# First attention: the exponentials of every second step made head by head on ScalarE, from PSUM, with bias and accumulated sum

## The chip, the cores and the metric

One Trainium2 chip, all of its 8 cores. Each core takes 8 of the 64 batch entries and has every weight; the cores do not talk to each other. The time is device microseconds of the slowest core, and a kernel's time is the median over its runs. Engines are called PE (TensorE), DVE (VectorE), ACT (ScalarE), POOL (GpSimd) and SP (SyncE). The profile shows one execution on its slowest core, here core 7.

## The reference, cut to what matters

The program is four layers, each an attention on a context of 77 tokens and a feed-forward part. The change concerns the attention of the first layer: 16 heads of 8 columns, 128 queries and 77 keys for each batch entry, with the usual softmax.

```python
x = x + _L0_xattn_ref(_layernorm(x, axis=-1), ctx_1024, L0_xattn_Wq, L0_xattn_bq, L0_xattn_Wk, L0_xattn_bk, L0_xattn_Wv, L0_xattn_bv)
x = x + _L0_ffn_ref(_layernorm(x, axis=-1), ...)
...                                   # three more layers
def _softmax(x, axis=-1):
    return jax.nn.softmax(x, axis=axis)
```

So for each head the kernel needs scores, their largest value in each row, the exponential of score minus largest (times a scale), the sum of the exponentials, and their product with the values, divided by the sum. The division is done late here, on the product.

## The kernel before, in words

The whole program is one stream of steps for each engine, written out by hand; nothing is scheduled by a tool, and engines meet at semaphores alone. Phases 0 to 7 are the four attentions and the four feed-forward parts; the heads of a phase (its first loads of work) are mixed into the last steps of the one before it.

`attention()` is shared by phases 0, 2 and 6, as its layers 0, 1 and 3. In layer 0 a step is half a batch entry (`G = 2`, eight heads): step i = 2b + g, 16 steps, and 3 more in which the last ones drain. A step's work is spread over three steps:

- In step i PE makes the scores of all eight heads (`scores`, L252, four matmuls into two PSUM banks, `score`). There is one such pair of banks, so the next step's scores wait until these have been read (L247).
- In the same step DVE takes the row maxima (L628), then subtracts them and writes the differences to `probs` in SBUF (L639), with which the banks are free (semaphore `s_free`); ACT makes one exponential of all 616 columns of it in place (L467, semaphore `p_ready`).
- One step later DVE sums the exponentials (L534) and inverts the sums (L539). Two steps later PE transposes them (L294, two times four), ACT copies both halves out of PSUM (L434, L440), PE multiplies them with the values (L317), and ACT copies the product (L450). The dividing is done in `add_out` on DVE, after one more transpose on PE (L231).

Between these stand the projections for the coming batch entry: the transposed x (PE L208, copied by ACT L390), the keys (PE L210, DVE L480), the queries (PE L220, copied by ACT L398 in four instructions) and the values (PE L223, DVE L489).

What sets the order is therefore each engine's own list. PE in a step with g = 0: transposes, values, scores, transposed x, product, keys; with g = 1: transposes, queries, scores, product. ACT with g = 0: the two copies of transposes, x, product, exponential; with g = 1: the two copies, four copies of queries, product, exponential. In the last layer's attention (layer 3, `FUSED`) the exponential is already made the other way, four heads of 205 columns in a step, straight from PSUM (L463), after DVE has made the negated, scaled maxima (L637). There the scores' banks come free with `p_ready`.

Of the kernel before, what the change touches and what calls it, by code (L numbers as in the profile page):

```python
# [11 lines left out]
ACT = mybir.ActivationFunctionType  # L12
# [82 lines left out]
def attention(k, z, phase, me, prev, sb, sem):  # L95
    nc = k.nc
# [52 lines left out]
    probs = [sb(f"probs{i}", [S, 2, SL * NK]) for i in range(3 if layer == 1 else 2)]  # L149
    probs_t = sb("probs_t", [128, 2, 512])  # L150
    peak, total = sb("peak", [S, HG]), sb("total", [S, HG])
    FUSED = layer == 3
    minus_peak = sb("minus_peak", [S, HG]) if FUSED else None
    recip = [sb(f"recip{i}", [S, HEADS if layer == 0 else HG]) for i in range(2 if layer == 0 else 1)]
    ybias = sb("ybias", [128, 128]) if layer == 1 else None
    score = k.psum[:, 0:2, :]
# [80 lines left out]
    def scores(pe, b, g, n):  # L237
        par = b % 2
        for i in map(TURNS.index, NEEDED[g]):

            pe.wait_ge(w_free[i % 2], before(b - 1, i) + 1)
        if n == 0:
            take(pe, 0)
            take(pe, 1)
        else:

            pe.wait_ge(*((p_ready, n) if FUSED else (s_free, FREED * n)))  # L247
        if layer == 0:

            for r in range(2):  # L250
                j = 2 * g + r
                last = nc.tensor.matmul(score[:, r, 0:SL * C], q_t[par][:, j * S:(j + 1) * S], k_t[par][:, :], start=True, stop=True)  # L252
        elif layer == 1:

            for c in range(SL):
                ch = g * SL + c
                last = nc.tensor.matmul(score[:, c // 2, c % 2 * 2 * C:(c % 2 + 1) * 2 * C], q_t[par][:, ch * S:(ch + 1) * S],
                                        k_t[par][:, ch * 2 * C:(ch + 1) * 2 * C], start=True, stop=True)
        else:
            if layer == 3:  # L260
                if n == 0:
                    pe.wait_ge(k.row_ready, 3)
                for r in range(2):

                    slots = score[:, r, 0:SL * NK].rearrange("p (s n) -> p s n", n=NK)
                    nc.tensor.matmul(slots[:, :, 0:C], k.ones16[:, :], k.mrow[:, b * C:(b + 1) * C].unsqueeze(1).to_broadcast([128, SL, C]),
                                     start=True, stop=False, skip_group_check=True)
            for c in range(SL):
                ch = g * SL + c
                for r in range(2):  # L270
                    rows = slice(64 * r, 64 * r + 64)
                    last = nc.tensor.matmul(score[:, r, c * NK:(c + 1) * NK], q_t[par][rows, ch * S:(ch + 1) * S],  # L272
                                            k_t[par][rows, ch * NK:(ch + 1) * NK],
                                            start=layer != 3, stop=True, skip_group_check=layer == 3)
        last.then_inc(s_full, 1)
# [146 lines left out]
    def scalar_step(act, i):  # L422
# [32 lines left out]
        if b < NB:  # L455
            p = probs[i % len(probs)][:, :, :]

            act.wait_ge(shifted, i + 1)
            if FUSED:

                for h in range(HG):
                    r, c = divmod(h, SL)
                    last = nc.scalar.activation(p[:, r, c * NK:(c + 1) * NK], score[:, r, c * NK:(c + 1) * NK], ACT.Exp,  # L463
                                                bias=minus_peak[:, h:h + 1], scale=SCALE, accum_out=total[:, h:h + 1])
                last.then_inc(p_ready, 1)
            else:
                nc.scalar.activation(p, p, ACT.Exp, scale=SCALE).then_inc(p_ready, 1)  # L467
# [56 lines left out]
    def heads_of(x, n):  # L524
        return x.rearrange("p r (s n) -> p r s n", n=n)

    def sums(dve, b, g, n, part):

        p = heads_of(probs[(n - 1) % len(probs)][:, :, :], NK)
        if part == 0 and FUSED:  # L530
            return
        if part == 0:
            dve.wait_ge(p_ready, n)
# [1 line left out]
        elif part == 1:  # L535

            over = recip[(b if g > 0 else b - 1) % 2][:, (g - 1) % G * HG:((g - 1) % G + 1) * HG] if layer == 0 else recip[0][:, :]
            dve.wait_ge(*((p_ready, n) if FUSED else (total_done, n)))
            nc.vector.reciprocal(over, total[:, :]).then_inc(recip_done, 1)  # L539
        elif layer != 0:  # L540
            dve.wait_ge(recip_done, n)
            nc.vector.tensor_tensor(p, p, recip[0][:, :].rearrange("p (r s) -> p r s", r=2).unsqueeze(3).to_broadcast([S, 2, SL, NK]),  # L542
                                    ALU.mult).then_inc(p_normed, 1)
# [41 lines left out]
    def vector_step(dve, i):  # L585
# [47 lines left out]
        if guest:  # L633
            guest.vector(dve, i, 3)
        dve.wait_ge(peak_done, FREED * (i + 1))
        if FUSED:
            nc.vector.tensor_scalar(minus_peak[:, :], peak[:, :], -SCALE, None, ALU.mult).then_inc(shifted, 1)  # L637
        else:
            nc.vector.tensor_tensor(heads_of(p, NK), heads_of(raw, NK),  # L639
# [45 lines left out]
    me.heads, me.steps = LN + 1 + len(AHEAD), G * NB + 3  # L685
    me.head = dict(tensor=tensor_head, scalar=scalar_head, vector=vector_head, gpsimd=gpsimd_head)
    me.step = dict(tensor=tensor_step, scalar=scalar_step, vector=vector_step, gpsimd=gpsimd_step)
    freed = (p_ready, G * NB) if FUSED else (s_free, FREED * G * NB)
    me.released = {0: [freed], 1: [freed], 2: [(t0_free, G * NB)], 3: [(t1_free, G * NB)], 4: [(o_ready, G * NB)],
                   6: [(w_free[0], turns.total[0])], 7: [(w_free[1], turns.total[1])]}  # L690
    if layer != 0:
# [1377 lines left out]
```

## Time and profile before

| | |
|---|---|
| median of 3 runs | 811.03 us (809.21 to 812.82) |
| profiled execution, its own time | 808.94 us |
| its span, slowest core (core 7) | 807.4 us; the cores 802.2 to 807.4 us |
| mean granted PE clock of the cores | 0.959 to 0.968 |
| busy: PE, DVE, ACT, POOL | 714.0 (88%), 484.6 (60%), 385.1 (48%), 129.5 us (16%) |
| first attention | from some 8 us to some 85 us of the span; its even stretch from 22 to 68 us |

Busy shares are over the whole span, in which the stages differ; what a change in the first attention is worth is read from that stage. PE's matmuls overlap, so its busy time is not its load at its fastest. In the timeline a row is one instruction or several in a row of one kind: start, time from the first's start to the last's end, engine, line, what it writes and reads, how many, and in brackets how long the engine had been idle and who ended that. Durations are as seen from outside: neighbours on ACT and on DVE overlap a little, so the start-to-start distance is often shorter than the duration.

### The profile page before, as it was taken

How to read it: one execution, taken by the hardware profiler on the slowest of the kernel's cores; microseconds unless marked ns; L12 is line 12 of the kernel's file. 1: busy time of each engine (PE TensorE's matmuls, PEld its weight loads, DVE VectorE, ACT ScalarE, POOL GpSimd, SP SyncE). 2: the span in 40 equal slices, each digit the busy share in tenths (PEclk: the TensorE clock that was granted, in tenths of full speed). 3: DMA queues.
4: the chain of work that ended last, by engine and by line, in shares of the span. 5: the costliest groups of instructions: out<-in, count | busy, mean ns of one | idle time of the engine just before them, and what ended most of it. 6: DMA issues, size and time to landing. Idle time of an engine off the chain costs nothing.

```text
span 807.4 us, 18389 instructions; the slowest of 8 cores (802.2 to 807.4 us)
## 1 busy us (share of the span) xinstructions
PE 714.0 (88%) x5769; PEld 601.3 (74%) x5769; DVE 484.6 (60%) x1385; ACT 385.1 (48%) x982; POOL 129.5 (16%) x214
## 2 busy tenths in 40 slices
PE   4998999889999899999999996988999898888733
PEld 2776999777887799998887874776777766766612
DVE  2897467798888476663434335743454665665552
ACT  2676333265656322224333423445877766666400
POOL 3210242200000122210000015620001111110100
PEclk9999799999999999999999998998999999999965
DMA  8920000000000110000000000000000000000000
GB/s 209 334 101 2 2 1 2 2 1 2 1 2 2 47 60 1 3 1 2 2 1 2 1 1 1 2 1 0 2 1 2 1 1 9 1 1 9 1 7 6
DMA packets 4373, 16.72 MB, mean 21 GB/s; under 512 B 684, under 2 KB 3309, under 8 KB 3514
## 3 DMA queue, kind: packets, MB, share of 16 engines
q1 hardware_dynamic: 4138, 15.48, 5.9%
q8 instruction: 51, 0.84, 0.4%
q14 instruction: 40, 0.33, 0.1%
q10 hardware_dynamic: 144, 0.08, 0.1%
HBM read 15.03 MB, written 0.52 MB: 19 GB/s over the span
## 4 chain that ended last, share of the span: by engine, by line
PE 68%; DVE 11%; issue 11%; ACT 5%; POOL 2%; DVEq 1%; DMA 0%; POOLq 0%; ACTq 0%
PE banks L1096 8%; PE banks L294 5%; PE banks L1108 4%; PE banks L234 4%; PE banks L773 4%; PE banks L816 3%; PE banks L216 3%; PE banks L272 3%; PE banks L223 3%; PE banks L220 2%; PE banks L317 2%; PE banks L1307 2%; PE banks L321 2%; PE banks L793 2%; PE banks L252 2%
## 5 line engine op out<-in xcount | busy, mean ns | idle before, releaser
L1096 PE MATMUL banks<-part_xn_t,w 128*128 128x128 f32 x768 | 103.9, 280 | 0.3 <-DVE part_h L1195 0.3
L1096 PEld LDWEIGHTS banks<-part_xn_t,w 128*128 128x128 f32 x768 | 95.5, 196 | 1.2 <-issue 1.2
L64 POOL TENSOR_SCALAR rstd<-moments 128x1 f32<-128x1 f32 x64 | 12.2, 190 | 470.6 <-DVE moments L58 470.3
L1108 PE MATMUL banks<-w,part_h 128*128 128x128 f32 x512 | 74.7, 279 | 0.1
L294 PE MATMUL banks<-constants,part_probs 128*77 128x128 f32 (+1 forms) x512 | 74.0, 281 | 0.2 <-issue 0.2
L294 PEld LDWEIGHTS banks<-constants,part_probs 128*77 128x77 f32 (+1 forms) x512 | 61.8, 151 | 9.6 <-issue 7.7
L628 DVE TENSOR_REDUCE part_peak<-banks 128x4 f32<-128x820 f32 (+1 forms) x48 | 44.9, 936 | 34.7 <-PE banks L272 28.7
L1108 PEld LDWEIGHTS banks<-w,part_h 128*128 128x128 f32 x512 | 64.8, 192 | 1.0 <-issue 0.2
L987 POOL TENSOR_TENSOR r_ex<-constants,r_shifted 128x8 f32<-128x8 f32 (+1 forms) x24 | 50.0, 2082 | 77.8 <-DVE r_shifted L983 77.8
L1208 DVE SCALAR_TENSOR_TENSOR x_all<-banks,part_gates,x_all 128x128 f32<-128x128 f32 x128 | 44.4, 346 | 21.9 <-PE banks L1108 16.8
L463 ACT ACTIVATE part_probs<-banks,part_minus_peak 128x205 f32<-128x205 f32 x128 | 53.3, 433 | 3.3 <-DVE part_minus_peak L637 3.2
L1159 ACT ACTIVATE part_silu<-banks 128x256 f32<-128x256 f32 x64 | 24.5, 383 | 52.4 <-PE banks L1096 46.0
L434 ACT ACTIVATE part_probs_t<-banks 77x512 f32<-77x512 f32 x64 | 37.9, 592 | 21.4 <-PE banks L294 21.2
L542 DVE TENSOR_TENSOR part_probs<-part_probs,part_recip 128x820 f32<-128x820 f32 (+1 forms) x48 | 45.0, 938 | 3.4
L440 ACT ACTIVATE part_probs_t<-banks 77x512 f32<-77x512 f32 (+1 forms) x64 | 38.0, 594 | 6.4 <-PE banks L294 6.4
L66 POOL TENSOR_TENSOR rstd<-rstd,constants 128x1 f32<-128x1 f32 x64 | 36.7, 573 | 10.1 <-POOL rstd L64 0.9
L816 PEld LDWEIGHTS banks<-v,part_probs_t 78*128 78x128 f32 x256 | 32.2, 192 | 7.4 <-issue 7.4
L450 ACT ACTIVATE w<-banks 128x256 f32<-128x256 f32 x32 | 12.3, 385 | 42.8 <-PE banks L322 42.8
L272 PE MATMUL banks<-part_k_t,part_q_t 64*128 64x205 f32 x256 | 32.5, 373 | 0.0
L816 PE MATMUL banks<-v,part_probs_t 78*128 78x65 f32 x256 | 32.2, 269 | 0.0
L216 PE MATMUL banks<-kv,w 128*128 128x205 f32 x128 | 30.0, 358 | 0.7 <-DVE x_all L1416 0.7
L1195 DVE TENSOR_TENSOR part_h<-banks,part_silu 128x256 f32<-128x256 f32 x64 | 26.9, 421 | 6.1 <-ACT part_silu L1159 5.2
(236 smaller groups left out, 1558.0 us busy)
## 6 DMA issues: line engine op xcount, KB each, us to landing
w<-in_w SPq DMA_DIRECT2D x1, 3076.0 KB, 24.1
w<-in_w SPq DMA_DIRECT2D x1, 2064.0 KB, 12.3
w<-in_w SPq DMA_DIRECT2D x1, 2060.0 KB, 14.7
w<-in_w SPq DMA_DIRECT2D x1, 2049.5 KB, 28.8
w<-in_w SPq DMA_DIRECT2D x1, 2049.0 KB, 9.2
w<-in_w SPq DMA_DIRECT2D x1, 1160.0 KB, 30.5
x_all<-in_x SPq DMA_DIRECT2D x4, 128.0 KB, 7.4
out_x<-x_all SPq DMA_DIRECT2D x4, 128.0 KB, 1.7
```

The lines of the kernel that those rows point to most:

```text
L216: last = nc.tensor.matmul(bank[:, j * NK:(j + 1) * NK], wk[:, ch * 128:(ch + 1) * 128], keys, start=True, stop=True)
L272: last = nc.tensor.matmul(score[:, r, c * NK:(c + 1) * NK], q_t[par][rows, ch * S:(ch + 1) * S], k_t[par][rows, ch * NK:(ch + 1) * NK], st ...
L294: last = nc.tensor.transpose(pt[part][0:height, j * 128:(j + 1) * 128], p[:, r, keys], k.ident)
L440: nc.scalar.activation(probs_t[0:height, 1, :], pt[1][0:height, :], ACT.Copy).then_inc(t1_free, 1)
L463: last = nc.scalar.activation(p[:, r, c * NK:(c + 1) * NK], score[:, r, c * NK:(c + 1) * NK], ACT.Exp, bias=minus_peak[:, h:h + 1], scale= ...
L542: nc.vector.tensor_tensor(p, p, recip[0][:, :].rearrange("p (r s) -> p r s", r=2).unsqueeze(3).to_broadcast([S, 2, SL, NK]), ALU.mult).the ...
L628: nc.vector.tensor_reduce(peak[:, :].rearrange("p (r s) -> p r s", r=2), heads_of(raw, NK), AX, ALU.max).then_inc(peak_done, 1)
L816: last = nc.tensor.matmul(pv[:, r, c * VD:(c + 1) * VD], probs_t[gg][:, r, c * S:(c + 1) * S], v[vp][:, gg * HG + 2 * c + r, :], start=Tru ...
L987: self.nc.gpsimd.tensor_tensor(self.ex, self.k.euler[:, 0:1].to_broadcast([128, self.e]), self.shifted, ALU.pow).then_inc(self.r.ex_ready, 1)
L1096: last = nc.tensor.matmul(up[n % UPS][:, j * 128:(j + 1) * 128], w_in[:, col:col + 128], xn_t[b % 2][:, :], start=True, stop=True)
L1108: last = nc.tensor.matmul(down[m % 2][:, i * 128:(i + 1) * 128], h[m % 4][:, (2 * i + c) * 128:(2 * i + c + 1) * 128], w_out[:, (u * PER + ...
L1208: nc.vector.scalar_tensor_tensor(out=row, in0=down[m % 2][:, i * 128:(i + 1) * 128], scalar=gates[bb % 2][:, e:e + 1], in1=row, op0=ALU.mu ...
```

## The change

In layer 0 the steps with g = 1 (every second one, eight of the 16) are made as in the last layer; those with g = 0 stay. In such a step DVE, after the maxima, makes only the negated, scaled maxima (128x8) and neither writes differences nor sums later. ACT makes eight exponentials of 77 columns each, from the PSUM banks, with the negated maximum as bias, and has each instruction's sum accumulated into a column of a new tile `total_fused`. The banks come free only with the last of the eight: the scores of the next step (g = 0) wait for `p_ready` instead of `s_free`. The reciprocal waits for `p_ready` and reads `total_fused`. Layers 1 and 3 compute as before.

```diff
-    FUSED = layer == 3
+    FUSED = {0: (1,), 1: (), 3: (0, 1, 2, 3)}[layer]
     minus_peak = sb("minus_peak", [S, HG]) if FUSED else None
+    total_of = [total, sb("total_fused", [S, HG]) if FUSED and layer == 0 else total]
...
-            pe.wait_ge(*((p_ready, n) if FUSED else (s_free, FREED * n)))
+            pe.wait_ge(*((p_ready, n) if layer != 1 and (g - 1) % G in FUSED else (s_free, FREED * n)))
...
-            if FUSED:
+            if g in FUSED:
+                raw = p if layer == 1 else score
                 for h in range(HG):
                     r, c = divmod(h, SL)
-                    last = nc.scalar.activation(p[:, r, c * NK:(c + 1) * NK], score[:, r, c * NK:(c + 1) * NK], ACT.Exp,
-                                                bias=minus_peak[:, h:h + 1], scale=SCALE, accum_out=total[:, h:h + 1])
+                    last = nc.scalar.activation(p[:, r, c * NK:(c + 1) * NK], raw[:, r, c * NK:(c + 1) * NK], ACT.Exp,
+                                                bias=minus_peak[:, h:h + 1], scale=SCALE, accum_out=total_of[1][:, h:h + 1])
                 last.then_inc(p_ready, 1)
...
+    def summed(n):
+        return sum(i % G not in FUSED for i in range(n))
...
-        if part == 0 and FUSED:
+        fused = (g - 1) % G in FUSED
+        if part == 0 and fused:
             return
...
-            dve.wait_ge(*((p_ready, n) if FUSED else (total_done, n)))
-            nc.vector.reciprocal(over, total[:, :]).then_inc(recip_done, 1)
+            dve.wait_ge(*((p_ready, n) if fused else (total_done, summed(n))))
+            nc.vector.reciprocal(over, total_of[fused][:, :]).then_inc(recip_done, 1)
...
-        if FUSED:
+        if g in FUSED:
             nc.vector.tensor_scalar(minus_peak[:, :], peak[:, :], -SCALE, None, ALU.mult).then_inc(shifted, 1)
```

The changed file has a few more lines, so L252 is L253 in it, L294 is L295, L317 is L318, L434, L440 and L450 are L435, L441 and L451, L463 and L467 are L465 and L469, and on DVE L534, L539, L628, L637 and L639 are L541, L546, L635, L644 and L646.

ACT, from the copies of transposes of a step with g = 1 to the copies two steps later, in the kernel before (`part_probs_t` is the transposes' copy, `part_o_t` the product's, `part_probs` the exponentials):

```order
L434 ACTIVATE part_probs_t<-banks 77x512
L440 ACTIVATE part_probs_t<-banks 77x512
L398 ACTIVATE part_q_t<-banks,w 32x128 x4
L450 ACTIVATE part_o_t<-banks 64x128
L467 ACTIVATE part_probs<-part_probs 128x616
L434 ACTIVATE part_probs_t<-banks 77x512
L440 ACTIVATE part_probs_t<-banks 77x512
```

And the same stretch of ACT in the changed kernel:

```order
L435 ACTIVATE part_probs_t<-banks 77x512
L441 ACTIVATE part_probs_t<-banks 77x512
L399 ACTIVATE part_q_t<-banks,w 32x128 x4
L451 ACTIVATE part_o_t<-banks 64x128
L465 ACTIVATE part_probs,part_total_fused<-banks,part_minus_peak 128x77 x8
L435 ACTIVATE part_probs_t<-banks 77x512
L441 ACTIVATE part_probs_t<-banks 77x512
```

One instruction of 616 columns has become eight of 77, in the same place of ACT's list; everything behind it is as it was.

DVE, from the maxima of a step with g = 1 through the following step with g = 0, before (`part_total` holds sums, `part_recip` their inverses):

```order
L628 TENSOR_REDUCE part_peak<-banks 128x8
L639 TENSOR_TENSOR part_probs<-banks,part_peak 128x616
L534 TENSOR_REDUCE part_total<-part_probs 128x8
L539 RECIPROCAL part_recip<-part_total 128x8
L72 TENSOR_SCALAR xn<-x_all,moments,rstd 128x128
L515 TENSOR_TENSOR part_y<-banks,part_recip 128x64 x2
L522 TENSOR_TENSOR x_all<-x_all,part_y 128x128
L489 TENSOR_TENSOR part_v<-banks,bias_rows 77x16x8
L628 TENSOR_REDUCE part_peak<-banks 128x8
L639 TENSOR_TENSOR part_probs<-banks,part_peak 128x616
L534 TENSOR_REDUCE part_total<-part_probs 128x8
L539 RECIPROCAL part_recip<-part_total 128x8
```

And in the changed kernel:

```order
L635 TENSOR_REDUCE part_peak<-banks 128x8
L644 TENSOR_SCALAR part_minus_peak<-part_peak 128x8
L541 TENSOR_REDUCE part_total<-part_probs 128x8
L546 RECIPROCAL part_recip<-part_total 128x8
L72 TENSOR_SCALAR xn<-x_all,moments,rstd 128x128
L517 TENSOR_TENSOR part_y<-banks,part_recip 128x64 x2
L524 TENSOR_TENSOR x_all<-x_all,part_y 128x128
L491 TENSOR_TENSOR part_v<-banks,bias_rows 77x16x8
L635 TENSOR_REDUCE part_peak<-banks 128x8
L646 TENSOR_TENSOR part_probs<-banks,part_peak 128x616
L546 RECIPROCAL part_recip<-part_total_fused 128x8
```

The subtraction of the step with g = 1 has become the small `part_minus_peak`, and the sum that stood behind the following step's subtraction is gone; the reciprocal there reads `part_total_fused`.

PE, around the scores of a step with g = 0, with the semaphores that each row waits for, before:

```order
L223 MATMUL banks<-w,ctx_t 77x128 [waits part0_w1_free]
L252 MATMUL banks<-part_k_t,part_q_t 128x308 [waits part0_w1_free,part0_w0_free,part0_s_free]
L252 MATMUL banks<-part_k_t,part_q_t 128x308
L208 MATMUL banks<-constants,xn 128x128 [waits part0_w0_free,xn_ready]
L317 MATMUL banks<-part_probs_t,part_v 32x128 [waits part0_t0_free,part0_t1_free,part0_o_ready]
L317 MATMUL banks<-part_probs_t,part_v 32x128 x7
```

And in the changed kernel:

```order
L224 MATMUL banks<-w,ctx_t 77x128 [waits part0_w1_free]
L253 MATMUL banks<-part_k_t,part_q_t 128x308 [waits part0_w1_free,part0_w0_free,part0_p_ready]
L253 MATMUL banks<-part_k_t,part_q_t 128x308
L209 MATMUL banks<-constants,xn 128x128 [waits part0_w0_free,xn_ready]
L318 MATMUL banks<-part_probs_t,part_v 32x128 [waits part0_t0_free,part0_t1_free,part0_o_ready]
L318 MATMUL banks<-part_probs_t,part_v 32x128 x7
```

The order is the same, and only the wait of the scores has gone from `part0_s_free` (DVE's subtraction) to `part0_p_ready` (ACT's last exponential); behind it on PE stand the transposed x, the product and the keys.

## Rows read from the trace of the kernel before

**Rows 1.** The page, chain that ended last: shares by engine

```profile
PE 68%; DVE 11%; issue 11%; ACT 5%; POOL 2%; DVEq 1%; DMA 0%; POOLq 0%; ACTq 0%
```

**Rows 2.** Windows: length, PE, PEld, DVE, ACT, POOL busy us (count), PEclk, DMA share, GB/s

```profile
22.12:68.26 46.14, 44.50 (x384) 33.69 (x385) 41.39 (x94) 34.16 (x79) 7.20 (x16) 1.00 0.51 177
```

**Rows 3.** Timeline of PE: start, time us, line, out<-in, shapes, count [idle before]

```profile
29.95 1.20 PE L252 MATMUL banks<-part_k_t,part_q_t 128*128 128x308 f32 x4
...
34.03 1.20 PE L252 MATMUL banks<-part_k_t,part_q_t 128*128 128x308 f32 x4
...
45.61 1.20 PE L252 MATMUL banks<-part_k_t,part_q_t 128*128 128x308 f32 x4
...
49.27 1.20 PE L252 MATMUL banks<-part_k_t,part_q_t 128*128 128x308 f32 x4
```

**Rows 4.** Timeline of DVE, maxima and subtraction of one step

```profile
31.52 0.79 DVE L628 TENSOR_REDUCE part_peak<-banks 128x8 f32<-128x616 f32 x1
32.41 0.80 DVE L639 TENSOR_TENSOR part_probs<-banks,part_peak 128x616 f32<-128x616 f32 x1
```

**Rows 5.** Timeline of ACT, from an exponential to the next product copy

```profile
33.31 0.72 ACT L467 ACTIVATE part_probs<-part_probs 128x616 f32<-128x616 f32 x1 [0.23 <-DVE part_probs L639]
...
36.41 0.27 ACT L450 ACTIVATE part_o_t<-banks 64x128 f32<-64x128 f32 x1
```

**Rows 6.** Timeline of ACT in the last attention: four heads of 205 columns

```profile
644.19 0.43 ACT L463 ACTIVATE part_probs<-banks,part_minus_peak 128x205 f32<-128x205 f32 x1
644.52 0.19 ACT L463 ACTIVATION_READ_ACCUMULATOR part_probs<-banks,part_minus_peak 128x1 f32 x1
...
645.74 0.22 ACT L463 ACTIVATION_READ_ACCUMULATOR part_probs<-banks,part_minus_peak 128x1 f32 x1
645.83 0.59 ACT L434 ACTIVATE part_probs_t<-banks 77x512 f32<-77x512 f32 x1
```

**Rows 7.** Groups by line and form, whole span: busy us, mean ns

```profile
L463 ACT ACTIVATE part_probs<-banks,part_minus_peak 128x205 f32<-128x205 f32 x128 | 53.3, 433 | 3.3 <-DVE part_minus_peak L637 3.2
...
L463 ACT ACTIVATION_READ_ACCUMULATOR part_probs<-banks,part_minus_peak 128x1 f32 x128 | 26.6, 208 | 0.0
...
L403 ACT ACTIVATE part_q_t<-banks,w 128x128 f32<-128x128 f32 x64 | 18.3, 370 | 11.5 <-PE banks L220 11.5
...
L637 DVE TENSOR_SCALAR part_minus_peak<-part_peak 128x4 f32<-128x4 f32 x32 | 6.8, 214 | 2.3
```

**Rows 8.** Timeline of ACT, then PE: a product that waited for ACT

```profile
72.69 0.59 ACT L440 ACTIVATE part_probs_t<-banks 77x512 f32<-77x512 f32 x1
...
73.53 1.07 PE L317 MATMUL banks<-part_probs_t,part_v 77*32 77x128 f32 x16 [0.58 <-ACT part_probs_t L440]
```

**Rows 9.** Timeline of PE, then DVE: the first steps

```profile
17.77 2.39 PE L252 MATMUL banks<-part_k_t,part_q_t 128*128 128x308 f32 x4 [0.35 <-DVE part_probs L639]
...
22.12 1.28 PE L252 MATMUL banks<-part_k_t,part_q_t 128*128 128x308 f32 x4 [0.20 <-DVE part_probs L639]
...
20.27 0.80 DVE L628 TENSOR_REDUCE part_peak<-banks 128x8 f32<-128x616 f32 x1 [1.72 <-PE banks L252]
```

**Rows 10.** Timeline of PE, then ACT: the last two steps

```profile
68.26 1.21 PE L252 MATMUL banks<-part_k_t,part_q_t 128*128 128x308 f32 x4
...
74.99 0.72 ACT L467 ACTIVATE part_probs<-part_probs 128x616 f32<-128x616 f32 x1
75.72 1.28 ACT L1138 ACT_TABLE_LOAD   x1
```

**Rows 11.** Timeline of PE: two idle stretches; windows behind them

```profile
78.60 1.17 PE L317 MATMUL banks<-part_probs_t,part_v 77*32 77x128 f32 x16 [2.60 <-ACT part_probs_t L440]
...
695.76 0.52 PE L1745 MATMUL banks<-constants,part_hq 128*128 128x128 f32 x3 [2.07 <-DVE part_hq L1526]
...
80.00:84.00 4.00, 3.06 (x20) 2.70 (x21) 0.39 (x2) 1.32 (x3) 1.65 (x1) 0.50 0.00 0
...
696.00:700.00 4.00, 4.00 (x42) 3.55 (x42) 1.74 (x3) 2.84 (x8) 0.00 (x0) 1.00 0.02 4
```

More of the change, by code:

```diff
@@ L687, in attention @@
     me.step = dict(tensor=tensor_step, scalar=scalar_step, vector=vector_step, gpsimd=gpsimd_step)
-    freed = (p_ready, G * NB) if FUSED else (s_free, FREED * G * NB)
+    freed = (p_ready, G * NB) if G - 1 in FUSED and layer != 1 else (s_free, FREED * G * NB)
     me.released = {0: [freed], 1: [freed], 2: [(t0_free, G * NB)], 3: [(t1_free, G * NB)], 4: [(o_ready, G * NB)],
```

## The prediction

> **What bounds the kernel now.** I read the chain of waits first. Its shares by engine say PE 68%, DVE 11%, ACT 5% [rows 1]: mostly the work stands in line for PE. That is an average, so the next view is the first attention by itself, in its even stretch from the scores of step 2 to those of step 14, six pairs of steps. It takes 46.14 us, 46.14 / 6 = 7.69 us a pair, and PE is busy for 44.50 of them, 96%, at a granted clock of 1.00, the 2.4 GHz level; DVE is busy for 41.39 and ACT for 34.16 [rows 2]. So PE sets the pace, DVE is close behind, and ACT has 2 us to spare in a pair. The timelines then show the loop that hides behind this: the scores have one pair of banks, so scores, maxima, whatever empties the banks, and the next scores follow one another. Before, the emptying is DVE's subtraction: 1.20 for the scores [rows 3], 0.11 until DVE starts, 0.89 to the start of the subtraction and 0.80 for it [rows 4], 3.0 us, less than half a pair (3.85). The loop has slack, and PE bounds.
>
> **What the change removes and adds.** In each pair DVE loses one subtraction of 0.80 [rows 4] and one sum of the same columns, and gets a small negation, 0.21 [rows 7]. DVE is not the bound, so I count that as nothing; PE's work is untouched.
>
> ACT loses one exponential of 0.72 us [rows 5] and gets eight, each with a read of the accumulator. The trace has no head of 77 columns, but the last attention has 205. There four heads take from 644.19 to 645.83, 0.41 each, and the last read ends 0.13 after the next instruction starts (645.74 + 0.22) [rows 6]. For the columns I compare two instructions that both have a bias from memory: 433 ns at 205 columns and 370 at 128 [rows 7], 0.82 ns a column. A head of 77 is 128 columns shorter, 0.105 us: 0.41 - 0.105 = 0.305. Eight heads keep ACT for 8 x 0.305 = 2.44 us, and the semaphore comes after 2.44 + 0.13 = 2.57. The bounds: if the read hid wholly behind the next head, the distance would be that from head to read, 0.33 [rows 6] less 0.105, about 0.22; if the distance did not shrink with the columns, 0.41. I take 0.305, as the rows closest in kind give it.
>
> **What that does to the loop.** The banks are now freed by the last of the eight, and ACT does these last in its list for the step. Count from the moment that they are done, T = 0, in one pair:
>
> - PE wakes 0.25 later (ACT's copy ends at 72.69 + 0.59, the product waiting for it starts at 73.53 [rows 8]), and the scores of the step with g = 0 take 1.20: 1.45.
> - DVE starts 0.11 later (17.77 + 2.39 = 20.16, maxima at 20.27 [rows 9]), subtraction 0.89 after that, done in 0.80, and ACT starts 0.10 later (32.41 + 0.80, exponential at 33.31 [rows 4, 5]): 3.35.
> - From that exponential ACT works through its list, two copies of transposes and four of queries, to the product's copy of the next step: 33.31 to 36.41, 3.10 [rows 5]: 6.45.
> - PE meanwhile: from scores to scores of g = 1 takes 3.66 (45.61 to 49.27) to 4.08 (29.95 to 34.03) [rows 3], so these start at 3.91 to 4.33, take 1.20, the product behind them 1.07 [rows 8], and its copy can start some 0.1 later: 6.29 to 6.71. The copy therefore starts at 6.45 to 6.71 and takes 0.27 [rows 5]: 6.72 to 6.98. DVE's negated maxima are ready for ACT at 5.11 to 5.53 + 0.11 + 0.89 + 0.21 + 0.10 = 6.42 to 6.84, in time.
> - The eight: 9.29 to 9.55.
>
> I take 9.35, near the lower end, because the slower spacing on PE holds waits for DVE and ACT that should shrink when DVE has less to do. So a pair goes from 7.69 to 9.35, 1.66 more. ACT, which had room on average, becomes the bound because it, PE and DVE no longer work beside each other but in one ring: PE stands still from 3.91 + (7.69 - 3.66) = 7.94 to 9.35 + 0.25 = 9.60.
>
> **The sum.** There are eight such steps. The first: DVE's maxima of step 1 start at 20.27; + 0.89 + 0.21 + 0.10 + 2.57 + 0.25 = 24.29 for the scores of step 2, which stood at 22.12 [rows 9]: 2.2 later. The next six pairs, to the scores of step 14 at 68.26: 6 x 1.66 = 10.0. The last: step 15's exponential started at 74.99 right behind the product's copy and let ACT load its next table at 75.72, after 0.73 [rows 10]; the eight hold ACT for 2.44 at the same place: 1.7. Together 2.2 + 10.0 + 1.7 = 13.9 us. Nothing takes it back: the feed-forward part behind it starts with that table load and needs every batch entry's result in turn. The profiled execution took 808.94, with a span of 807.4; it would take 822.8. It lies 2.1 below the median of the runs shown, 811.03, so I set the sum on the median: 824.9 us.
>
> **The rivals.**
> The fixed part rules: a head costs 0.41 although it has 77 columns. For it: the read of the accumulator, 208 ns [rows 7], does not depend on columns. Against: two widths of instruction with a bias do differ by column. The eight then take 8 x 0.41 + 0.13 = 3.41, 0.84 more, eight times: 831.6.
>
> PE's clock falls: PE now stands still for 1.66 us in each pair. For it: after 2.60 us of idle time the rows show 0.50, the 1.2 GHz level, in the window behind it. Against: after 2.07 us the clock was still 1.00 in the window behind [rows 11], and 1.66 is less. The scores then take 2.39 as at the start [rows 9] instead of 1.20, in seven steps, 7 x 1.19 = 8.3 more: 833.2. The first pause, 22 to 24.3, is the longest, so a single such fall is likelier than seven.
>
> The read hides: the heads follow at 0.22, so the eight take 8 x 0.22 + 0.13 = 1.89, 0.68 less, eight times 5.4: 819.5. Against it: at 205 columns the next head starts 0.09 after the read does, not before it [rows 6]. The Trainium skill, page "ScalarE: Activation LUTs", section "What ACT_TABLE_LOAD costs", counts an instruction with a pointer bias as about 280 ns + 0.833 ns a column with some 93 ns of overlap between neighbours; for 205 columns that is 451 ns against 433 in this trace, and for 77 columns it is, as an estimate from that page, 344 - 93 = 251 ns from head to head with no term for a read, 2.1 us for the eight and 821 for the whole.
>
> Not slower: ACT simply has the room. For it: ACT is busy for 34.16 / 6 = 5.69 of 7.69 us a pair; less 0.72 and plus 2.44 it would be 7.41, still below, and PE, busy for 44.50 of 46.14, would stay the bound; with DVE out of the way PE's 1.64 us of idle time could close, 809.4. Against it: the ring. All but the eight takes 6.72, so it pays only if the eight take under 7.69 - 6.72 = 0.97, 0.12 a head, and the accumulator's read alone is 208 ns.
>
> **How the numbers follow.** My forecast 0.62, the unshrunk head 0.10, the clock 0.12, the hidden read 0.12, not slower 0.04. The range reaches down to the hidden read, 819.5, and up to 832.5, past the unshrunk head and close to the clock in all seven pairs; outside it lie the last rival, part of the clock's and the ends of the others, under 0.2 together. About 0.5%, 4 us, is what a measurement of this kernel can tell from no change: slower than 815.1 is 0.94, within 0.04 and faster 0.02.
>
> **What would show it.** In the changed profile: heads of 77 columns some 0.305 apart; the scores of step 2 near 24.3; scores of g = 0 some 9.35 apart, with PE waiting for ACT's exponentials right before them; DVE idle for some 3 us of a pair; granted clock 1.00 through the stretch; and from the feed-forward part on the same work, some 14 us later. The prediction is wrong if the pairs still take about 7.7 us, if PE doesn't wait for ACT there, or if the later phases differ by more than 2 us.

## The result and the profile after

The changed kernel takes 831.38 us in the median, against 810.82 for the kernel before on the same chip; the ratio is 1.0252, 95% interval 1.0233 to 1.0271. It is slower, by 20.6 us, where 13.9 were forecast: the time lies 6.5 above the forecast and inside the range. (One of the changed kernel's four executions, and some in most later series, were slowed on the cores of one die, whatever the kernel: the median here still counts that one and is 830.55 without it, while the ratio and all that follows leave such executions out.) The profiled execution took 829.88, with a span of 828.3 on core 0; the cores lie between 824.5 and 828.3.

Shares of the chain that ended last, after, by engine and its first lines, to set beside [rows 1]:

```profile
PE 65%; issue 11%; DVE 11%; ACT 9%; POOL 2%; DVEq 1%; DMA 0%; ACTq 0%; POOLq 0%
PE banks L1103 8%; ACT part_probs L465 4%; PE banks L295 4%; PE banks L1115 4%; PE banks L235 4%; PE banks L780 4%; PE banks L823 3%; PE banks L217 3%; PE banks L273 3%; PE banks L224 3%; PE banks L221 2%; PE banks L253 2%; PE banks L764 2%; PE banks L1314 2%; PE banks L322 2%
```

ACT went from 5% to 9%, and the new exponentials (L465) are the second line of the chain. Who waited for that line, in us and times:

```profile
  PE banks L253: 11.5, 7
```

That is the scores of seven steps, 1.9 us at the first and 1.5 to 1.6 at each of the others. The timeline of PE shows them, with the idle time before each row in brackets; the scores of g = 0 stand at 46.47 and 55.81:

```profile
46.47 1.27 PE L253 MATMUL banks<-part_k_t,part_q_t 128*128 128x308 f32 x4 [1.62 <-ACT part_probs L465]
...
55.81 1.27 PE L253 MATMUL banks<-part_k_t,part_q_t 128*128 128x308 f32 x4 [1.61 <-ACT part_probs L465]
```

A pair takes 9.3 us (37.16 to 83.64 for five, 9.30 each), 7.69 before [rows 2]. What PE waits for, on ACT:

```profile
43.77 0.33 ACT L465 ACTIVATE part_probs<-banks,part_minus_peak 128x77 f32<-128x77 f32 x1
43.99 0.19 ACT L465 ACTIVATION_READ_ACCUMULATOR part_probs<-banks,part_minus_peak 128x1 f32 x1
44.08 0.32 ACT L465 ACTIVATE part_probs<-banks,part_minus_peak 128x77 f32<-128x77 f32 x1
...
46.09 0.23 ACT L465 ACTIVATION_READ_ACCUMULATOR part_probs<-banks,part_minus_peak 128x1 f32 x1
46.18 0.60 ACT L435 ACTIVATE part_probs_t<-banks 77x512 f32<-77x512 f32 x1
```

The eight keep ACT from 43.77 to 46.18, 2.41 us, 0.301 a head; the last read ends at 46.32, and PE starts at 46.47.

To see where the 20.9 us between the two spans arise, ACT's table loads serve as marks, as each stands where one part of the program ends: ahead of the first attention, behind it, in the second attention, and behind that. After, core 0:

```profile
8.60 1.28 ACT L391 ACT_TABLE_LOAD   x1 [8.60 <-PE banks L209]
92.96 1.28 ACT L1145 ACT_TABLE_LOAD   x1
179.88 1.28 ACT L469 ACT_TABLE_LOAD   x1 [1.26 <-DVE part_probs L646]
295.36 1.28 ACT L1166 ACT_TABLE_LOAD   x1 [1.39 <-PE banks L1103]
```

The kernel before, core 7, its second load being that of [rows 10]:

```profile
9.02 1.28 ACT L390 ACT_TABLE_LOAD   x1 [9.02 <-PE banks L208]
...
162.21 1.28 ACT L467 ACT_TABLE_LOAD   x1 [1.25 <-DVE part_probs L639]
274.98 1.28 ACT L1159 ACT_TABLE_LOAD   x1 [0.47 <-PE banks L1096]
```

| stretch, from load to load | before, core 7 | after, core 0 | | medians of 8 cores |
|---|---|---|---|---|
| to the first load | 9.02 | 8.60 | -0.42 | |
| A: first attention | 66.70 | 84.36 | +17.66 | 66.72, 83.70 |
| B: first feed-forward, start of the second attention | 86.49 | 86.92 | +0.43 | 85.28, 86.88 |
| C: second attention and its hand-over | 112.77 | 115.48 | +2.71 | 111.25, 115.43 |
| the rest, to the end of the span | 532.42 | 532.94 | +0.52 | |

The forecast knew A alone, with 13.9. Two things came on top: 3 to 4 us in A, and 3 us in B and C, whose code is unchanged. By the medians of the cores B and C grew by more, 1.6 and 4.2: the core that was slowest before, 7, is one on which they were long already (86.49 and 112.77, against 82.71 and 111.26 on core 0). Both things show PE at half rate. Here is the first pair after, PE's scores of steps 2, 3 and 4:

```profile
23.72 2.39 PE L253 MATMUL banks<-part_k_t,part_q_t 128*128 128x308 f32 x4 [1.86 <-ACT part_probs L465]
...
30.75 2.26 PE L253 MATMUL banks<-part_k_t,part_q_t 128*128 128x308 f32 x4
...
37.16 1.27 PE L253 MATMUL banks<-part_k_t,part_q_t 128*128 128x308 f32 x4 [1.61 <-ACT part_probs L465]
```

And a window over the first of them, then one from core 1 (columns as in [rows 2]):

```profile
23.00:26.00 3.00, 2.28 (x5) 1.40 (x5) 0.00 (x0) 1.51 (x6) 0.00 (x0) 1.00 0.99 294
26.50:32.00 5.50, 5.50 (x29) 4.50 (x26) 2.17 (x6) 3.03 (x7) 0.74 (x2) 0.50 1.03 308
```

The same four matmuls take 2.39 and 2.26 instead of 1.27 and 1.20: the 1.2 GHz level. The first pair lasts 13.44 us, the later ones 9.3. The granted clock, last but two in a window's row, says 1.00 all the same on core 0, but 0.50 on core 1, as on five others. On all eight cores the scores of step 3 took 1.96 to 2.26, and the first pair 12.2 to 13.5. Before, the scores of step 2 took 1.28 behind a pause of 0.20 [rows 9].

### The profile page after: what moved, and what is told of

Read it like the earlier page. It is cut to its first block, busy times and chain, and to the rows that moved or that the text cites. A ratio compares the mean times of both kernels' runs of the same rounds, so it can differ in the third digit from the quotient of the medians.

```text
span 828.3 us, 18493 instructions; the slowest of 8 cores (824.5 to 828.3 us)
## 1 busy us (share of the span) xinstructions
PE 724.7 (87%) x5769; PEld 609.9 (74%) x5769; DVE 474.2 (57%) x1377; ACT 398.6 (48%) x1102; POOL 129.5 (16%) x214
## 4 chain that ended last, share of the span: by engine, by line
PE 65%; issue 11%; DVE 11%; ACT 9%; POOL 2%; DVEq 1%; DMA 0%; ACTq 0%; POOLq 0%
PE banks L1103 8%; ACT part_probs L465 4%; PE banks L295 4%; PE banks L1115 4%; PE banks L235 4%; PE banks L780 4%; PE banks L823 3%; PE banks L217 3%; PE banks L273 3%; PE banks L224 3%; PE banks L221 2%; PE banks L253 2%; PE banks L764 2%; PE banks L1314 2%; PE banks L322 2%
## 5 line engine op out<-in xcount | busy, mean ns | idle before, releaser
L64 POOL TENSOR_SCALAR rstd<-moments 128x1 f32<-128x1 f32 x64 | 12.2, 190 | 487.6 <-DVE moments L58 487.4
L635 DVE TENSOR_REDUCE part_peak<-banks 128x4 f32<-128x820 f32 (+1 forms) x48 | 45.0, 938 | 57.9 <-PE banks L253 29.8
L295 PE MATMUL banks<-constants,part_probs 128*77 128x128 f32 (+1 forms) x512 | 76.1, 286 | 0.2 <-issue 0.2
L465 ACT ACTIVATE part_probs<-banks,part_minus_peak 128x205 f32<-128x205 f32 (+1 forms) x192 | 73.0, 399 | 4.1 <-DVE part_minus_peak L644 3.8
L295 PEld LDWEIGHTS banks<-constants,part_probs 128*77 128x77 f32 (+1 forms) x512 | 63.5, 154 | 9.7 <-issue 7.8
L435 ACT ACTIVATE part_probs_t<-banks 77x512 f32<-77x512 f32 x64 | 37.9, 592 | 21.5 <-PE banks L295 21.5
L441 ACT ACTIVATE part_probs_t<-banks 77x512 f32<-77x512 f32 (+1 forms) x64 | 38.1, 596 | 8.0 <-PE banks L295 7.9
L465 ACT ACTIVATION_READ_ACCUMULATOR part_probs<-banks,part_minus_peak 128x1 f32 x192 | 40.3, 210 | 0.0
L253 PE MATMUL banks<-part_k_t,part_q_t 128*128 128x308 f32 x64 | 24.4, 511 | 13.2 <-ACT part_probs L465 11.5
L451 ACT ACTIVATE w<-banks 128x256 f32<-128x256 f32 x32 | 12.3, 383 | 43.2 <-PE banks L323 43.2
```

What stands on the lines that cost most here:

```text
L295: last = nc.tensor.transpose(pt[part][0:height, j * 128:(j + 1) * 128], p[:, r, keys], k.ident)
L441: nc.scalar.activation(probs_t[0:height, 1, :], pt[1][0:height, :], ACT.Copy).then_inc(t1_free, 1)
L465: last = nc.scalar.activation(p[:, r, c * NK:(c + 1) * NK], raw[:, r, c * NK:(c + 1) * NK], ACT.Exp, bias=minus_peak[:, h:h + 1], scale=SC ...
L635: nc.vector.tensor_reduce(peak[:, :].rearrange("p (r s) -> p r s", r=2), heads_of(raw, NK), AX, ALU.max).then_inc(peak_done, 1)
```

## Experiments

**The wait alone.** The theory (the ring) is that the time goes because the banks are freed at the end of eight instructions that stand last in ACT's list; a rival is that the wait on ACT costs by itself. In the kernel before, only the wait was moved, run twice:

```diff
-            pe.wait_ge(*((p_ready, n) if FUSED else (s_free, FREED * n)))
+            pe.wait_ge(*((p_ready, n) if FUSED or (layer == 0 and g == 0) else (s_free, FREED * n)))
```

> The kernel before with one part of the change alone: the scores of every step with g = 0 wait for the last exponential instead of the subtraction; the exponential is still one instruction of 616 columns. Theory of the ring (the wait costs only because the eight instructions make scores, maxima, ACT's list and the exponentials longer together than PE's 7.69 us a pair): all but the exponentials took 6.72 to 6.98 us, plus 0.72 is 7.44 to 7.70, so nothing: 810 to 813 us. Rival, the wait is the price whatever stands behind it: 0.1 + 0.72 + 0.1 us later eight times, 818 us.

812.04 us, a single time, so once more:

> Once more the kernel before with only the scores' wait moved, behind each odd step, from VectorE's subtraction to ScalarE's exponential (one instruction as before). Ring theory: the wait alone costs under 0.3 us in each pair, pairs 7.7 to 8.0 us, 810 to 813 us. Rival (the wait is what costs): pairs over 8.5 us, 818 us and more.

Ratio 1.0026, interval 1.0009 to 1.0043: some 2 us. Pairs of 7.7 us, PE's scores of g = 0 without any idle time before them:

```profile
45.49 1.27 PE L252 MATMUL banks<-part_k_t,part_q_t 128*128 128x308 f32 x4
...
53.15 1.27 PE L252 MATMUL banks<-part_k_t,part_q_t 128*128 128x308 f32 x4
```

The rival falls: by itself the wait costs some 2 us, and the rest only with the eight in front of it.

**Banks or ACT's load.** Here DVE subtracts in all steps and frees the banks as before, and the eight read the differences in SBUF (bias zero):

```diff
-            pe.wait_ge(*((p_ready, n) if layer != 1 and (g - 1) % G in FUSED else (s_free, FREED * n)))
+            pe.wait_ge(*((p_ready, n) if layer == 3 and (g - 1) % G in FUSED else (s_free, FREED * n)))
...
-                raw = p if layer == 1 else score
+                raw = p if KEPT else score
...
-                                                bias=minus_peak[:, h:h + 1], scale=SCALE, accum_out=total_of[1][:, h:h + 1])
+                                                bias=zero[:, :] if KEPT else minus_peak[:, h:h + 1], scale=SCALE, accum_out=total_of[1][:, h:h + 1])
...
-        if g in FUSED:
+        if g in FUSED and not KEPT:
```

> The changed kernel with the other part alone: in steps with g = 1 ACT makes eight instructions of 77 columns with accumulated sums and a bias from memory (a tile of zeros), but DVE still subtracts into SBUF and frees the banks, and the scores wait for the subtraction as before. ACT has the same work as in the changed kernel. Ring: ACT needs 7.4 us of the 7.69 us a pair and nothing holds PE, so pairs stay near 7.7 and only the last step's 1.7 remains: 811 to 814 us. Rival, ACT's load itself is the price: pairs of 9.3 us again, 829 us or more.

Both theories missed: ratio 1.0398 (1.0309 to 1.0488), 843.1 to 848.3 us, slower than the changed kernel; stretch A 97.5 us. PE, from the scores of one step with g = 0 to those of the next:

```profile
46.23 1.20 PE L255 MATMUL banks<-part_k_t,part_q_t 128*128 128x308 f32 x4
...
49.98 1.92 PE L320 MATMUL banks<-part_probs_t,part_v 77*32 77x128 f32 x16 [2.15 <-ACT part_probs_t L443]
...
54.47 2.19 PE L255 MATMUL banks<-part_k_t,part_q_t 128*128 128x308 f32 x4
...
58.99 1.20 PE L255 MATMUL banks<-part_k_t,part_q_t 128*128 128x308 f32 x4
```

And ACT, the end of the eight and what stood behind them:

```profile
48.44 0.19 ACT L469 ACTIVATION_READ_ACCUMULATOR part_probs<-part_probs,part_zero 128x1 f32 x1
48.65 0.59 ACT L437 ACTIVATE part_probs_t<-banks 77x512 f32<-77x512 f32 x1
```

The scores come at once (46.23), but the next product needs the copies of transposes, and these stand behind the eight in ACT's list. The pause of 1.6 us ahead of the scores has become one of 2.15 ahead of the product, and behind this one PE runs at half rate (product 1.92 instead of 1.07, scores 2.19 instead of 1.20). So the eight are tied to PE in two ways, by the banks and by ACT's order. To part order from load, one more: as above, but ACT issues the eight of an odd step (`heads`) in the step behind it, after both copies.

```diff
+        if layer == 0 and g == 0 and i >= 2:
+            heads(act, i - 1)
         in_slot(b, g, 1, evacuate_act)
...
-        if b < NB:
+        if b < NB and not (layer == 0 and g == 1):
```

> As in the kernel with the subtraction kept, the eight exponentials read SBUF with a bias of zero, and the banks are released by VectorE's subtraction. But ScalarE now issues the eight of an odd step only in the step behind it, after both copies of the turned exponentials (they are not needed before the step after that). List theory: what made that kernel slow was that the copies stood behind the eight in ScalarE's order, so TensorE's product waited for them and paused long enough to lose its rate; with the eight behind the copies the pairs fall back to 7.7 to 8.1 us, 811 to 817 us. Load rival: the 2 us more that ScalarE works in each pair cost by themselves, wherever they stand: pairs of 9.3 us and more, 829 us and over.

Ratio 1.0087 (1.0057 to 1.0116), 816.7 to 818.0 us: 25 us faster for the same instructions in another order. On the slowest core (6) all scores from step 3 on take 1.20, so PE keeps 2.4 GHz. But the pairs take some 8.45, between the two expectations:

```profile
51.61 1.20 PE L255 MATMUL banks<-part_k_t,part_q_t 128*128 128x308 f32 x4
...
58.91 1.07 PE L297 MATMUL banks<-constants,part_probs 128*77 128x128 f32 x8 [0.53 <-ACT part_probs L432]
...
60.04 1.20 PE L255 MATMUL banks<-part_k_t,part_q_t 128*128 128x308 f32 x4
```

```profile
51.61:60.04 8.43, 7.62 (x67) 5.65 (x66) 6.03 (x14) 7.62 (x29) 0.70 (x2) 1.00 0.01 3
```

The window over this pair, the second piece, has PE and ACT busy 7.62 of 8.43 us each, and the transposes now wait for the eight (0.53). Of the changed kernel's 1.6 us a pair this version still pays 0.76 (8.45 - 7.69), 0.53 of it in that wait; the rest went with the two ties. Whether a place for the eight that nothing waits for would cost nothing was not tried. Its time also holds two more table loads of 1.28 us, since the last eight now fall behind the feed-forward part's first function.

**The size of the eight.** Without the accumulated sum (DVE sums as before):

```diff
-                                                bias=minus_peak[:, h:h + 1], scale=SCALE, accum_out=total_of[1][:, h:h + 1])
+                                                bias=minus_peak[:, h:h + 1], scale=SCALE, **({} if layer == 0 else dict(accum_out=total_of[1][:, h:h + 1])))
```

> The changed kernel without the accumulated sums: eight exponentials with bias from PSUM, and DVE sums them as before. Ring: the distance from head to head falls from 0.30 to 0.22 us, the eight from 2.54 to some 1.87, 0.67 less eight times: pairs of 8.6 us, 826 us. Rival, the read of the accumulator is hidden or DVE's added sum takes its place: no difference, 831 us.

818.5 and 821.0 us, less than the ring alone gives. ACT's eight on core 0, then PE's scores of two steps with g = 0 on core 4:

```profile
39.64 1.83 ACT L465 ACTIVATE part_probs<-banks,part_minus_peak 128x77 f32<-128x77 f32 x8
41.31 0.62 ACT L435 ACTIVATE part_probs_t<-banks 77x512 f32<-77x512 f32 x1
```

```profile
49.47 1.27 PE L253 MATMUL banks<-part_k_t,part_q_t 128*128 128x308 f32 x4 [0.88 <-ACT part_probs L465]
...
58.02 1.27 PE L253 MATMUL banks<-part_k_t,part_q_t 128*128 128x308 f32 x4 [0.88 <-ACT part_probs L465]
```

The eight take 1.67 instead of 2.41, so the reads cost 0.092 a head, and a pair follows one for one: 8.55, 0.75 less. Stretch A is 9.0 shorter than in the changed kernel; eight times 0.74 is 5.9 of it, and with the shorter first pause (1.13 us on core 0) the slow first pair went too on five of the eight cores (8.81 us on core 4). Leaving out heads 4 to 7 in the odd steps from the third on gives another point:

```diff
-                for h in range(HG):
+                for h in range(HG if layer == 3 or i == 1 else 4):
```

> The changed kernel in which steps 3, 5, ... 15 make the exponentials of four of the eight heads only (the others are left out; step 1 makes all). Ring: four times 0.30 less in each of seven steps, pairs of 9.30 - 1.20 = 8.10 us, 8.4 us less, 823 us. Rival, the eight are mostly hidden and something else holds PE: less than 3 us less, 828 us or more.

Ratio 1.0119 (1.0098 to 1.014), 818.2 to 820.6 us; pairs 8.09 (31.88 to 39.97), where the ring says 9.30 - 4 x 0.301 = 8.10:

```profile
31.88 1.27 PE L253 MATMUL banks<-part_k_t,part_q_t 128*128 128x308 f32 x4 [0.38 <-ACT part_probs L465]
...
39.97 1.27 PE L253 MATMUL banks<-part_k_t,part_q_t 128*128 128x308 f32 x4 [0.35 <-ACT part_probs L465]
```

Three lengths of the eight, 1.2, 1.67 and 2.41 us, give pairs of 8.09, 8.55 and 9.30. That is the ring, as a line of slope one.

**The slow first pair.** Three kernels ask whether 3 to 4 us of stretch A are the pause ahead of step 2's scores, with PE at half rate behind it. First: step 1 stays as before, the other odd steps change.

```diff
+    fuses = lambda i: i % G in FUSED and (layer != 0 or i > 1)
...
-            if g in FUSED:
+            if fuses(i):
...
```

> The changed kernel with step 1 as in the kernel before; steps 3, 5, ... 15 are changed. Theory of the cold start (besides the ring, PE's matmuls stay at the low clock until 33 us because PE stands still at 22 us, before its clock had risen): the 1.6 us at the start and 3.9 us in the first pair go, 826 us, and four matmuls of the scores of step 2 take 1.2 to 1.3 us, not 2.39. Rival, only the ring: 1.6 us go, 830 us. Rival, each of the eight steps costs the same: 20.6 / 8 = 2.6 go, 829 us.

Then only step 1 changes (`i == 1` in place of `i > 1`):

> The kernel before with step 1 alone changed. Cold start: the 1.6 us of the first step and 3.9 us of low clock behind it come, 816 us, and PE's matmuls stay at the low rate until some 33 us. Only the ring: 1.6 us, 812.5 us. Each step alike: 2.6 us, 813.5 us.

And the changed kernel with eight spare products (matmuls of 128 columns whose results are overwritten; each shows as two instructions) in that one pause:

```diff
+        if layer == 0 and i == 2:
+            filler(pe, 8, 5)
         if layer == 0 and b < NB:
             scores(pe, b, g, i)
```

> The changed kernel with eight idle matmuls (the identity with itself, into a bank that is not used then) ahead of the scores of step 2, so that PE does not stand still there. Cold start: PE's clock rises near 22 us as before, and 3.9 us of the first pair go, 827.5 us. Rival, the first pair is longer because of its waits and not of the clock: no difference, 831 us, or up to 1 us more for the added work.

Measured, in this order: 823.8 and 826.2 us; ratio 1.0063 (1.0046 to 1.008), so 5.1 us for a single step; and 825.8, a single time. PE's scores of steps 2 and 4 with step 1 plain:

```profile
22.25 1.71 PE L254 MATMUL banks<-part_k_t,part_q_t 128*128 128x308 f32 x4
...
31.96 1.27 PE L254 MATMUL banks<-part_k_t,part_q_t 128*128 128x308 f32 x4 [1.61 <-ACT part_probs L466]
```

Of steps 2 and 3 with only step 1 changed (core 2, one of those on which the fall came):

```profile
24.02 2.39 PE L254 MATMUL banks<-part_k_t,part_q_t 128*128 128x308 f32 x4 [2.81 <-ACT part_probs L466]
...
31.05 2.26 PE L254 MATMUL banks<-part_k_t,part_q_t 128*128 128x308 f32 x4
```

The fall is not certain. Of the same steps on core 0 of the same execution, behind a pause as long as the changed kernel's:

```profile
23.45 1.28 PE L254 MATMUL banks<-part_k_t,part_q_t 128*128 128x308 f32 x4 [1.85 <-ACT part_probs L466]
...
27.15 1.20 PE L254 MATMUL banks<-part_k_t,part_q_t 128*128 128x308 f32 x4
```

Stretch A is 68.2 on the two cores without it (0 and 4), 1.5 above before, and 70.3 to 72.6 on the six others.

And of steps 2 to 4 with the pause filled (the L345 row is the filling):

```profile
21.80 1.95 PE L345 MATMUL banks<-constants 128*128 128x128 f32 x16
...
24.13 1.27 PE L253 MATMUL banks<-part_k_t,part_q_t 128*128 128x308 f32 x4 [0.39 <-ACT part_probs L471]
27.82 1.20 PE L253 MATMUL banks<-part_k_t,part_q_t 128*128 128x308 f32 x4
...
33.40 1.27 PE L253 MATMUL banks<-part_k_t,part_q_t 128*128 128x308 f32 x4 [1.61 <-ACT part_probs L471]
```

Filled, the first pair falls from 13.44 to 9.27 us (24.13 to 33.40) although the scores come no earlier. Stretch A is in the median 78.74 with step 1 plain, 12.0 above before, where the forecast's own terms without that pair give 2.2 + 5 x 1.66 + 1.7 = 12.2; 81.49 with the pause filled, 14.8 above; and 83.70 in the changed kernel, 17.0 above. Filled, the two cores without any fall (4 and 7) take 80.18, 13.5 above; on the six others the rate fell behind a later pause of 1.6 us. The cause of the slow first pair is settled: it is PE's rate behind the first pause.

**The pauses at the hand-overs.** Now the 3 us in B and C. In the changed kernel, spare products also fill the pause of 4.45 us at the end of the first attention and those of about 1 us around the end of the second (seven more, ahead of an output projection there, are not shown):

```diff
+        if layer == 0 and i == G * NB:
+            pe.wait_ge(o_ready, i - 2)
+            filler(pe, 18, 4)
+        if layer == 1 and i >= G * NB - 1:
+            pe.wait_ge(o_ready, i - 2)
+            filler(pe, 9, 4)
         if i >= 2:
             value_product(pe, b, g, i)
```

> The changed kernel with spare products on TensorE (results overwritten) in the pause ahead of the scores of step 2, in the 4.45 us pause of the first attention's hand-over, and in the pauses of about 1 us around the second attention's last steps. Clock theory: what the 20.9 us hold beyond the ring (six pairs, start and last step: 13.5) is TensorE at half rate behind these pauses; filled, the first pair comes to 9.3 us, the stretches of both hand-overs run at full rate, and the time falls by 5 at the start, 2 to 4 at the first hand-over and 1 to 3 at the second, to 819 to 823 us. Rival: only the first pair comes back, the later 3 us are something else (ScalarE's work, a transfer): 825 to 827 us.

Ratio 1.0135 (1.0093 to 1.0177), 820.5 to 822.7 us; by the two ratios that is 9.5 less than the changed kernel. The first hand-over of the changed kernel, PE's product behind the pause and a window from there:

```profile
95.83 1.92 PE L318 MATMUL banks<-part_probs_t,part_v 77*32 77x128 f32 x16 [4.45 <-ACT part_probs_t L441]
```

```profile
95.00:100.00 5.00, 4.17 (x26) 3.54 (x26) 0.39 (x2) 1.44 (x4) 0.97 (x1) 0.50 0.01 2
```

Filled, the spare products and the product behind them:

```profile
88.64 4.18 PE L347 MATMUL banks<-constants 128*128 128x128 f32 x36
93.25 1.07 PE L320 MATMUL banks<-part_probs_t,part_v 77*32 77x128 f32 x16 [0.43 <-ACT part_probs_t L455]
```

Stretch B is 81.9 on all eight cores instead of 85.5 to 87.0: 5.0 in the median came back, more than the 1.6 by which B had grown. Stretch C is 114.8 on all, against 115.43: nearly nothing. The same in the kernel before, first with 22 spare products at the first hand-over alone, then with 11 there and those of the second:

> The kernel before with 22 idle matmuls in PE's pause of 2.60 us at the hand-over to the feed-forward part (76.0 to 78.6 us). If the pause makes the clock fall there: transposes 1.97 to 1.04, product 1.92 to 1.07, and the first products, 84.9 to 90.4 us at the low clock, at half their time, together 4.5 us less, 806.5 us. Rival, the later shorter waits of 0.9 us each make it fall all the same: no difference, 811 us.

> The kernel before with spare products in the 2.60 us pause of the first attention's hand-over and in the pauses of about 1 us around the second attention's last steps. Clock theory: the rows of before at half rate behind these pauses (79 to 90 and 264 to 267.5) come back: 2 to 4 us at the first, about 1 us at the second, 805.5 to 808.5 us. Rival: the stretch behind is set by other engines, or the spare products cost what the rate gives: 809 to 811 us.

The 22 lasted 5.08 us, longer than the pause of 2.60 [rows 11], and put off the product behind them by 2.2 (5.11 us behind the table load, 2.88 before); stretch B stayed at 85.0 (85.28 before). No ratio came of this run. The shorter filling gave a ratio of 1.0001 (0.9986 to 1.0016), no change. Its table loads on core 7:

```profile
158.50 1.28 ACT L479 ACT_TABLE_LOAD   x1 [1.26 <-DVE part_probs L651]
...
273.15 1.28 ACT L1171 ACT_TABLE_LOAD   x1 [0.47 <-PE banks L1108]
```

3.7 us are gained at the third load (158.50 against 162.21), and half is given back in C, 114.6 on all cores against 111.2 to 112.8: around the second attention the spare products cost more than the rate they keep. No version here beats the kernel before. Filling the first hand-over alone, with 11, was not tried.

## Why the prediction was right, and where it missed

**The ring: right.** Head 0.301 (0.305 forecast), eight 2.41 (2.44). From the end of the eight, T, to the first of the next eight: T is 37.16 - 0.15 = 37.01, the first head starts at 43.77, 6.76 (6.72 to 6.98). Wake-up 0.15 behind the last read (0.25). Pair 9.30 (9.35). DVE waits 2.14 (1.63 in the pair behind it) and 0.92 us a pair for the scores (3 forecast). The three lengths of the eight show that the pair follows ACT's list one for one, and the wait by itself costs some 2 us in all.

The head of 77 columns was bounded by rows of 205 and 128, and that held: 0.301 with the read, 0.209 without. By the Trainium skill, page "ScalarE: Activation LUTs", section "What ACT_TABLE_LOAD costs", such a head is, as an estimate from its 280 ns + 0.833 ns a column less 93 ns of overlap, 251 ns; this trace differs both ways, 209 without the read and 301 with it, and the measurement decides.

**Start and end: right.** The scores of step 2 came 1.60 later on a core that began 0.42 earlier, 2.02 (2.2 forecast). From step 14's scores to the table load, 9.32 instead of 7.46, 1.86 (1.7).

**Inside the range in part by luck.** The upper end, 832.5, was set by two rivals, a head that stays at 0.41, whose 831.6 the measured time all but meets, and a clock that falls in all seven pairs; the heads take 0.301, and the clock fell in few of the pairs. What filled the distance is PE's rate, in two places that the sum put at nothing: behind the first pause, and behind the first attention. And by one of its own signs the prediction is wrong: the later phases differ by more than 2 us.

**The first term that missed: "PE's work is untouched".** The sum has no term for PE's rate; the rival that had one counted a fall as 1.19 us, the scores alone, and said that the first pause was the likeliest place. The place was right and the price wrong: behind that pause every row of PE doubles, not only the scores (product 1.92, transposes 1.91), and the pair lasts 13.44 instead of 9.30, 4.1 more on core 0 and 2.9 to 4.2 on the others. With it the stretch adds up: 2.02 + 6 x 1.61 + 4.14 + 1.86 = 17.7, and 17.66 were measured. In the later pairs the rival came true rarely: of the 48 scores of g = 0 behind a pause of 1.6 us (six on each core), two ran at half rate, and the one pair that followed such scores within the stretch (core 1, 46.18 to 56.82) took 10.6. In three other kernels with these pauses it was 5, 6 and 5 of 48 (step 1 plain, first pause filled, all filled).

**The second: "the later phases differ by no more than 2 us".** On the slowest cores they differ by 0.43 + 2.71 + 0.52 = 3.7. In B the half rate is shown, as filling takes it away, but not that the longer pause brings it. Behind the pause of 4.45 us all eight cores run at half rate; before, behind one of 2.60, six did, and B was 84.9 to 86.5 on them and 82.7 on the two others, one of which is core 0:

```profile
79.14 1.07 PE L317 MATMUL banks<-part_probs_t,part_v 77*32 77x128 f32 x16 [2.61 <-ACT part_probs_t L440]
```

With step 1 alone changed the pause is 2.60 as well, and B is 86.5 on all eight cores, here core 1:

```profile
81.70 1.92 PE L319 MATMUL banks<-part_probs_t,part_v 77*32 77x128 f32 x16 [2.60 <-ACT part_probs_t L442]
```

So what decides whether the rate falls there stays open. In C too only the form is shown. The same sixteen matmuls took 3.25 after, around 281 us:

```profile
281.69 3.25 PE L235 MATMUL banks<-w,part_o_t 128*128 128x128 f32 x16 [0.84 <-ACT part_o_t L451]
```

and 2.02 before, on the same core 0:

```profile
260.75 2.02 PE L234 MATMUL banks<-w,part_o_t 128*128 128x128 f32 x16 [0.84 <-ACT part_o_t L450]
```

The pause ahead is 0.84 in both. Over all kernels the median of C is 111.1 to 115.4 without an edit there, in steps: with no fall, with one (before's core 7), with two. What decides how many there are in unchanged code stays open; the filling could not tell, as its own cost hides it (114.8, on all cores).

**My own expectations of the experiments** missed most with the subtraction kept (814 or 829, it was 843): I had thought of the banks as the one tie, and of ACT's load as the other theory, where the place in ACT's list was the second tie.

## What to carry to other kernels

When work moves to an engine that has room, ask what stands behind it in that engine's list and who waits for that: the same eight instructions cost 32 us in one place of the list and 7 in another. Add up the ring (wait, work, wake-up) rather than busy shares. And price a new pause on PE at more than its length: where it drops the rate, everything behind it doubles for some microseconds. The falls here came mostly at the start and at hand-overs, and not on every core, so look there first and read all cores.

## What the runs showed of the hardware

- On core 0 the granted clock is shown as 1.00 from the start of the trace, although the scores take 2.39 us at 17 us and again at 23.72, twice the later time. There the durations tell the level, the column doesn't; on core 1 it shows 0.50 behind the first pause (26.5 to 32 us).
- A pause of 1.6 us in each 9.3 us kept 2.4 GHz in 46 of 48 cases in the changed kernel; of five of 2.15 us with the subtraction kept (core 0, 38 to 84 us) two were followed by a product wholly at half rate, two by one partly so, one by none. The pause ahead of step 2, 1.86 to 2.12 us behind work that had itself run at half rate, lost it (or kept it from rising) on all eight cores; with step 1 alone changed two cores kept it behind the same pause. The Trainium skill, page "TensorE: Matmul & The Clock Gate", section "A second HAM failure mode: psum-queue depth-cycling", says that a loop over PSUM banks with short idle times between groups can make the clock go to and fro; the kernel with the subtraction kept agrees (2.15 us, product 1.92), the changed kernel's later pairs mostly do not.
- An exponential of 77 columns that reads PSUM follows the last at 0.30 us, one that reads SBUF at 0.34 (45.78 to 46.14, 46.48, 46.82), both with accumulated sum.
